# Layer norm 5 and the q, k, v of layer 2 moved from the second thread to the first, stacks in units, maxima in two parts, every layer norm's scale and shift on ScalarE

## The chip, the cores and the metric

The kernel runs on one core of one Trainium2 chip. The metric is the device time of one execution in microseconds (us), and less is better. One execution handles all eight batch entries.

## The reference, cut to what matters

Four layers run one after the other on x of shape (8, 512, 128). Each layer is layer norm, scale and shift, an attention block, a gated residual, then the same again with a feed-forward block. The change touches the layer norms and the two softmax attentions (layers 2 and 3).

```python
for layer in range(4):
    sa, ca, ga, sb, cb, gb = modulation(layer)           # per batch entry and channel
    h = _layernorm(x) * (1 + ca) + sa
    x = x + ga * attn[layer](h)     # 0 linear, 1 rwkv6, 2 causal softmax, 3 full softmax
    h = _layernorm(x) * (1 + cb) + sb
    x = x + gb * ffn[layer](h)      # 0 controller, 1 and 2 experts, 3 mixture of depths
# layer 2's attention: 16 heads of width 8 over all 512 tokens, causal
qkv = x @ w_qkv + b_qkv
attn = softmax(where(causal, einsum('bhqd,bhkd->bhqk', q, k) * scale, -inf))
out = einsum('bhqk,bhkd->bhqd', attn, v) @ w_out + b_out
# layer 3's attention: 8 heads of width 16, no mask, values summed over the heads
xn = _layernorm(x) * gamma + beta
```

## The kernel before, in words

One batch entry is a tile of 128 channels (partitions) by 512 tokens. The work on it is cut into two **threads**. The first thread loads x and runs layers 0 and 1: layer norms 1 to 4, `a0`, `f0`, `a1`, `f1`, ending with `x_pass` (L1281). The second thread runs layers 2 and 3: layer norm 5 (on `x_pass`), `a2`, layer norm 6, `f2`, layer norms 7 and 8, `a3`, layer norm 9, `f3`, ending with the output. The first thread of entry 0 runs alone; then a loop of seven **passes** runs the first thread of entry i+1 beside the second thread of entry i; then the second thread of entry 7 runs alone.

Each engine executes its instructions in one fixed order, and the order in which the two threads alternate on an engine is a table of counts (`ORDER`: so many steps of the second thread, so many of the first). A wait is a semaphore wait of the whole engine, so a step of one thread that is not ready also holds the steps of the other thread behind it on that engine. `WARM` is a second table: at 118 fixed places the second thread issues that many **dummy matmuls** (L382) whose result is never used; they keep TensorE working where it would stand idle. There are 196 of them in a pass, 82 in the first thread alone and 153 in the second thread alone.

A layer norm (L399 to L444) works on halves of 256 tokens: TensorE subtracts the mean (L405), ScalarE squares (L421), TensorE takes the variance (L411), ScalarE takes logarithm and exponential (L427, L431), VectorE multiplies by the result (L438) and then scales and shifts (L441), with a wait between the two.

Softmax attention (L1353 to L1580): VectorE splits q and k into three bf16 parts (L1330 to L1336). TensorE repeats the parts into **stacks** (L1363 in `a2`, L1367 in `a3`), in four rounds that each make two q stacks and two k stacks; ScalarE evicts the q stacks (L1485), VectorE the k stacks (L1539). Then come the steps: scores for the maxima (L1465), maxima on VectorE (L1549 with the causal mask in `a2`, L1552 in `a3`), which after each four steps are written as three bf16 parts (L1561, L1568), turned into rows on TensorE (L1448) and copied on ScalarE (L1506). Seven steps later the scores are made again in transposed form (L1412), less the maximum (L1416), ScalarE takes the exponential (L1497), GpSimd clears the upper triangle in `a2` (L1521), and TensorE multiplies with the values (L1435). The values are spread out head by head on VectorE at step 1 (L1576). The time between the first score product and the first transposed one is called the **fill** below.

## Time and profile before

| | us |
|---|---|
| three timed runs | 3026.83, 3043.81, 3041.31 |
| their median | 3041.31 |
| the profiled execution's own time | 3031.27 |
| its span, first to last instruction | 3029.5 |
| loads and weights, until x of entry 0 is transposed | 74.6 |
| first thread alone, entry 0 | 175.0 |
| one pass, x copied out to x copied out | 351.5 |
| second thread alone, entry 7 | 323.1 |

The span is a sum of four pieces: the setup, the first thread alone, seven passes of which the middle ones agree within 0.2 us, and the second thread alone. TensorE is busy in 86% of the span, VectorE in 63%, ScalarE in 37%, GpSimd in 5%. What a change to a pass is worth counts seven times, what it does to either end once.

### The profile page before, as it was taken

What the parts mean: (1) busy time and instruction counts of PE and PEld (TensorE: products, weight loads), DVE (VectorE), ACT (ScalarE), POOL (GpSimd) and SP (SyncE); (2) the same over time, 40 slices, a digit from 0 to 9 for tenths busy, and PEclk for the clock granted to TensorE, in tenths of its full rate; (3) what the DMA queues carried; (4) which work ended last, traced back from release to release, by engine and by line L of the source; (5) the groups of instructions that cost most, each with busy time, mean ns of one, the idle gap of its engine ahead of it and who ended that gap; (6) DMA issues with size and microseconds to landing.
All of it is one profiled execution on the core that took longest, in us unless ns stands there. A gap on an engine that the chain in (4) does not pass through costs nothing.

```text
span 3029.5 us, 50729 instructions
## 1 busy us (share of the span) xinstructions
PE 2609.6 (86%) x16512; PEld 1264.1 (42%) x16721; DVE 1923.7 (63%) x4826; ACT 1132.4 (37%) x2316; POOL 146.5 (5%) x516
## 2 busy tenths in 40 slices
PE   2778998889998898989988898989989899988876
PEld 2443443535344353534435353443535343442324
DVE  3356567765766767765766757666576657676454
ACT  0223434344243334434243443434344343433231
POOL 0000100011000100001000100002000010002000
PEclk8869899999999999999998999999999999998897
DMA  5000000000000000000000000000000000000000
GB/s 194 4 1 4 2 14 1 5 5 15 0 2 9 1 15 1 1 8 15 1 2 5 5 15 1 1 9 1 15 1 1 5 15 1 2 4 1 14 1 4
DMA packets 19464, 30.49 MB, mean 10 GB/s; under 512 B 3366, under 2 KB 13555, under 8 KB 18548
## 3 DMA queue, kind: packets, MB, share of 16 engines
q1 hardware_dynamic: 19188, 27.01, 2.6%
q8 instruction: 149, 2.44, 0.3%
q14 instruction: 127, 1.04, 0.1%
HBM read 24.91 MB, written 2.10 MB: 9 GB/s over the span
## 4 chain that ended last, share of the span: by engine, by line
PE 67%; DVE 17%; issue 8%; ACT 6%; SPq 1%; DVEq 0%; DMA 0%; ACTq 0%; POOL 0%; POOLq 0%
PE bank L1435 9%; PE bank L382 7%; PE bank L1465 4%; PE bank L1412 3%; PE bank L1416 3%; PE bank L405 3%; PE bank L411 2%; PE bank L635 2%; PE bank L1673 2%; PE bank L1674 2%; DVE small L1552 1%; PE bank L759 1%; PE bank L1179 1%; PE bank L817 1%; PE bank L1367 1%
## 5 line engine op out<-in xcount | busy, mean ns | idle before, releaser
L1497 ACT ACTIVATE wide<-bank 128x512 f32<-128x512 f32 (+3 forms) x768 | 336.8, 488 | 382.9 <-PE bank L1416 381.4
L382 PE MATMUL bank<-stack_rows,identb 128*128 128x512 bf16 x1277 | 353.0, 403 | 10.7 <-issue 8.1
L1435 PE MATMUL bank<-wide 128*64 128x512 f32 (+3 forms) x1536 | 349.3, 533 | 11.6 <-POOL wide L1521 9.3
L1549 DVE CUSTOM_DVE_ANT_0 bank<-bank,const 128x128 f32<-128x128 f32 (+3 forms) x512 | 248.6, 507 | 154.9 <-PE bank L1465 147.3
L1465 PE MATMUL bank<-tiles 128*128 128x512 bf16 (+4 forms) x752 | 218.9, 351 | 91.4 <-ACT max_rows L1506 33.3
L1521 POOL TENSOR_SCALAR_AFFINE_SELECT wide<-wide 128x128 f32<-128x128 f32 x512 | 146.3, 293 | 2663.0 <-ACT wide L1497 2656.5
L1552 DVE TENSOR_REDUCE small<-bank 128x1 f32<-128x512 f32 x256 | 166.6, 685 | 68.8 <-remote 38.8
L382 PEld LDWEIGHTS bank<-stack_rows,identb 128*128 128x128 bf16 x1371 | 137.0, 105 | 172.0 <-issue 64.5
L1412 PE MATMUL bank<-tiles 64*128 64x256 bf16 (+2 forms) x738 | 173.0, 339 | 9.1 <-ACT wide L1497 4.8
L1465 PEld LDWEIGHTS bank<-tiles 64*128 64x128 bf16 (+1 forms) x768 | 60.4, 96 | 275.0 <-issue 92.6
L438 DVE TENSOR_TENSOR sq<-bank,rstd 128x256 f32<-128x256 f32 x144 | 60.6, 421 | 160.3 <-ACT rstd L431 160.3
L421 ACT ACTIVATE sq<-bank 128x256 f32<-128x256 f32 x144 | 52.6, 383 | 286.6 <-PE bank L405 285.1
L1506 ACT ACTIVATE max_rows<-bank 128x512 bf16<-128x512 f32 x96 | 57.3, 597 | 221.3 <-PE bank L1448 221.3
L1416 PE MATMUL bank<-max_rows,minus_max 32*128 32x512 bf16 (+3 forms) x768 | 131.6, 339 | 3.7 <-issue 3.6
L1485 ACT ACTIVATE tiles<-bank 128x512 bf16<-128x512 f32 x128 | 71.3, 597 | 169.0 <-PE bank L1367 100.8
L1539 DVE CAST tiles<-bank 128x512 bf16<-128x512 f32 x128 | 82.5, 686 | 71.1 <-PE bank L1363 44.6
L1435 PEld LDWEIGHTS bank<-wide 128*64 128x64 f32 x1536 | 82.9, 139 | 86.0 <-issue 58.4
L411 PE MATMUL bank<-sq,const 128*128 128x256 f32 x288 | 98.6, 460 | 12.2 <-ACT sq L421 11.8
L1754 ACT ACTIVATE wide<-bank 128x512 f32<-128x512 f32 x64 | 38.2, 597 | 142.9 <-PE bank L1674 142.9
L1412 PEld LDWEIGHTS bank<-tiles 64*128 64x128 bf16 (+1 forms) x768 | 54.2, 96 | 87.6 <-ACT wide L1497 52.6
L1416 PEld LDWEIGHTS bank<-max_rows,minus_max 32*128 32x128 bf16 x768 | 36.2, 91 | 104.8 <-issue 99.1
L411 PEld LDWEIGHTS bank<-sq,const 128*128 128x128 f32 x288 | 55.9, 221 | 56.6 <-ACT sq L421 39.5
(476 smaller groups left out, 4657.2 us busy)
## 6 DMA issues: line engine op xcount, KB each, us to landing
wide<-in_L_ffn_attention_mask SPq DMA_DIRECT2D x8, 1024.0 KB, 5.3
f<-in_L_ffn_f SPq DMA_DIRECT2D x1, 2048.0 KB
f<-in_f_down SPq DMA_DIRECT2D x1, 2048.0 KB
x_tok<-in_L_attn_x SPq DMA_DIRECT2D x8, 256.0 KB, 2.9
out<-tiles SPq DMA_DIRECT2D x8, 256.0 KB, 2.8
tiles<-in_f_raw SPq DMA_DIRECT2D x1, 1728.0 KB
tiles<-in_stack_const SPq DMA_DIRECT2D x1, 1536.0 KB
wide<-in_wmod SPq DMA_DIRECT2D x1, 1536.0 KB
```

The costliest lines, as they stand in the source:

```text
L382: nc.tensor.matmul(ps[bank][:], (zerosb if added else identb)[:], stack_rows[:, 0, 0, :], start=not added, stop=not added, skip_group_chec ...
L405: nc.tensor.matmul(b[v], k("center"), src[:, half_of(v)], start=True, stop=True).then_inc(sem(f"ln_mean{th}"), 1)
L411: nc.tensor.matmul(b[2 + v], mean_m, s[:, half_of(v)], start=True, stop=True).then_inc(sem(f"ln_var{th}"), 1)
L1412: nc.tensor.matmul(ps[T_BANK[half]][:, o:T], k_stack[s][r, 128 * j:128 * j + 128], q_stack[s][r, o:T], start=True, stop=False, tile_positi ...
L1416: nc.tensor.matmul(ps[T_BANK[half]][:, o:T], minus_max[r, :], max_rows[r, p % 2, o:T], start=False, stop=True, tile_position=(r.start, 0), ...
L1435: nc.tensor.matmul(ps[7][64 * half:64 * half + 64, o:T], values[:, c:c + 64], exps[:, (2 * v + half) % 8, o:T], start=v % (steps // 2) == ...
L1465: nc.tensor.matmul(ps[S_BANK[half]][:, 0:L], q_stack[s][r, 128 * i:128 * i + 128], k_stack[s][r, 0:L], start=True, stop=True, tile_positio ...
L1497: nc.scalar.activation(exps[:, e % 8, o:T], ps[T_BANK[half]][:, o:T], ACT.Exp).then_inc(sem("att_exp"), 1)
L1521: nc.gpsimd.affine_select(exps[:, e % 8, o:o + 128], exps[:, e % 8, o:o + 128], [[1, 128]], ALU.is_ge, 0.0, base=0, channel_multiplier=-1) ...
L1539: nc.vector.tensor_copy(k_stack[s], ps[5 + e][:]).then_inc(sem("att_stD"), 1)
L1549: nc.vector.tensor_tensor_reduce(ps[S_BANK[half]][:, 0:L], ps[S_BANK[half]][:, 0:L], k("causal")[:, T - L:T], 1.0, -3.0e38, ALU.add, ALU.m ...
L1552: nc.vector.tensor_reduce(top, ps[S_BANK[half]][:], AX.X, ALU.max).then_inc(sem("att_max"), 1)
```

## The change

- Layer norm 5, the q, k and v products of layer 2 and the split into parts leave the second thread and stand at the end of the first (`qkv2_pe`, `qkv2_act`, `qkv2_dve`). The parts and v get buffers of their own, in the first thread's `w[9]` to `w[11]` and `state`, with waits that keep the first thread from writing there too early.
- The stacks are made in two units for each round (one q stack with one k stack), and each unit waits for its own evictions alone.
- The maxima are written as two bf16 parts, not three.
- The spreading of the values of layer 2 (L1576) goes from VectorE to GpSimd, from SBUF; ScalarE copies v there first.
- In all nine layer norms the scale and shift is an `Identity` activation on ScalarE, after VectorE's product.
- The output's transposed copy goes to `X2` instead of `u[0]`, and the wait for its store moves accordingly.
- `ORDER` and `WARM` hold other numbers. A pass now has 131 dummy matmuls, the first thread alone 107, the second alone 164. ScalarE loads its table of functions 10 times in a pass, 8 before.

```diff
 WARM = {
-    "beside": [2, 6, 0, 5, 2, 5, 8, 2, 0, 1, 1, 6, 3, 8, 4, 1, 1, 0, 0, 0, 0, 0, 0, 0, 0, 0, 0, 0, 1, 2, 2, 0, 0, 0, 1, 2, 1, 0, 2, 0, 1, 0, 0,
+    "beside": [0, 0, 2, 2, 2, 1, 0, 0, 2, 1, 2, 5, 0, 0, 2, 0, 1, 2, 0, 0, 1, 0, 2, 0, 0, 0, 0, 0, 0, 0, 0, 2, 0, 0, 2, 1, 0, 0, 0, 0, 0, 0, 0,
...
             for v in range(2):
                 yield
+                act.wait_ge(sem(f"ln_norm{th}"), at(it, f"ln_norm{th}", 2 * n - 1 + v))
+                i = nc.scalar.activation(dst[:, half_of(v)], s[:, half_of(v)], ACT.Identity, scale=scale, bias=bias)
+            i.then_inc(sem(f"ln_h{th}"), 1)
...
-                nc.vector.tensor_tensor(s[:, half_of(v)], b[v], r[:, half_of(v)], ALU.mult).then_inc(sem(own), 1)
-                yield
-                dve.wait_ge(sem(own), step(it, own))
-                i = nc.vector.tensor_scalar(dst[:, half_of(v)], s[:, half_of(v)], scale, bias, ALU.mult, ALU.add)
-            i.then_inc(sem(f"ln_h{th}"), 1)
+                nc.vector.tensor_tensor(s[:, half_of(v)], b[v], r[:, half_of(v)], ALU.mult).then_inc(sem(f"ln_norm{th}"), 1)
...
+        def qkv2_dve(dve, it):
+            yield
+            dve.wait_ge(sem("a2_q"), at(it, "a2_q"))
+            nc.vector.tensor_scalar(sq[:], ps[0][:], vec("bq2"), 1.0 / np.sqrt(8.0), ALU.add, ALU.mult)
+            yield
+            dve.wait_ge(sem("a2_k"), at(it, "a2_k"))
+            nc.vector.tensor_scalar(rstd[:], ps[1][:], vec("bk2"), None, ALU.add).then_inc(sem("vector1"), 1)
+            yield
+            dve.wait_ge(sem("vector1"), step(it, "vector1"))
+            yield from att_parts_dve(dve, it, "a2_parts", "vector1", q2_part, k2_part, sq[:], rstd[:])
...
-                if causal:
-                    for which in range(2):
-                        if b >= 1:
-                            evicted = ("att_stA", "att_stD")[which]
-                            yield
-                            pe.wait_ge(sem(evicted), at(it, evicted, 8 * a + 2 * b))
-                        for j in range(3):
-                            stacked(which, b, j)
-                else:
+                    pe.wait_ge(sem(("a2_parts", "a3_parts")[a]), at(it, ("a2_parts", "a3_parts")[a]))
+                for unit in range(2):
                     if b >= 1:
                         yield
-                        pe.wait_ge(sem("att_stA"), at(it, "att_stA", 8 * a + 2 * b))
-                        pe.wait_ge(sem("att_stD"), at(it, "att_stD", 8 * a + 2 * b))
+                        pe.wait_ge(sem("att_stA"), at(it, "att_stA", 8 * a + 2 * b - 1 + unit))
+                        pe.wait_ge(sem("att_stD"), at(it, "att_stD", 8 * a + 2 * b - 1 + unit))
                     for j in range(3):
-                        for which in range(2):
-                            stacked(which, b, j)
+                        stacked(0, b, unit, j)
+                        stacked(1, b, 1 - unit, j)
...
         def a2_pool(pool, it):
+            pool.wait_ge(sem("a2_vt"), at(it, "a2_vt"))
+            pool.wait_ge(sem("att_stQ"), at(it, "att_stQ", 1))
+            pool.sem_inc(sem("pool_waited"), 1)
+            for par in range(2):
+                i = nc.gpsimd.tensor_tensor(*masked_values(4, par, k("head8"), v2), ALU.mult)
+            i.then_inc(sem("a2_vc"), 1)
...
-                    for e in range(3):
+                    for e in range(2):
...
-                if n == 1:
+                if n == 1 and not causal:
...
+            yield from ln_pe(pe, it, 1, 5, x_pass, "x_passed", 1, "ln5")
+            yield from qkv2_pe(pe, it)
...
-            yield from ln_pe(pe, it, 2, 1, x_pass, "x_passed", 1, "ln5")
```

What the change does to the order shows at three places. The first is TensorE at the start of a pass, before: the first rows are layer norm 5, the x of the other entry, and q of layer 2 (L1604).

```order
L2426 UNCONDITIONAL_BRANCH
L2426 ISA
L405 MATMUL bank<-x_pass,const 128x256 x2
L382 MATMUL bank<-stack_rows,identb 128x512 x2
L410 ISA
L411 MATMUL bank<-sq,const 128x256
L410 REGISTER_ALU
L411 MATMUL bank<-sq,const 128x256
L382 MATMUL bank<-stack_rows,identb 128x512 x6
L459 ISA
L461 MATMUL bank<-const,x_tok 128x128 x4
L1600 MATMUL bank<-bias_parts,onesb 128x512
```

The same place in the changed kernel. A pass opens with the stacks of layer 2 (L1405), behind the wait for the parts (the ISA row).

```order
L2452 UNCONDITIONAL_BRANCH
L383 MATMUL bank<-stack_rows,identb 128x512 x4
L1419 ISA
L1405 MATMUL bank<-tiles,stack_rows 64x512 x24
L461 REGISTER_ALU
L462 ISA
L464 MATMUL bank<-const,x_tok 128x128 x4
L1423 REGISTER_ALU
L1405 MATMUL bank<-tiles,stack_rows 64x512 x12
```

Layer norm 5 and its dummies are gone from here. The second place is TensorE at the end of a pass in the changed kernel, after the product (L2061) that ends the last feed-forward.

```order
L2066 MATMUL bank<-tiles 128x512
L411 REGISTER_ALU
L412 MATMUL bank<-sq,const 128x256
L383 MATMUL bank<-stack_rows,identb 128x512 x2
L2070 REGISTER_ALU
L2072 MATMUL bank<-const,X 128x128 x4
L1301 REGISTER_ALU
L1302 MATMUL bank<-hp,wqkv 128x512
L1303 MATMUL bank<-hp,wqkv 128x512
L1305 MATMUL bank<-bias_parts,onesb 128x512
L1308 MATMUL bank<-wqkv,hp 128x128 x4
```

The variance of layer norm 5 (L412) now stands between the scatter of the second thread (L2066) and its last transposes (L2072); the q, k and v products come behind the transposes. The third place is ScalarE in the middle of `f2`, before: the table of functions is loaded once ahead of the tanh of the experts (L1754).

```order
L1746 ACTIVATE tiles<-bank 128x512 x2
L427 ACTIVATE rstd<-bank,const 128x256
L431 ACTIVATE rstd<-rstd 128x256 x2
L375 ACT_TABLE_LOAD
L1751 REGISTER_ALU
L1754 ACTIVATE wide<-bank 128x512
```

And in the changed kernel (L1779 is the tanh).

```order
L422 ACTIVATE sq<-bank 128x256 x2
L376 ACT_TABLE_LOAD
L1779 ACTIVATE wide<-bank 128x512
L371 ACT_TABLE_LOAD
L427 REGISTER_ALU
L428 ACTIVATE rstd<-bank,const 128x256 x2
L432 ACTIVATE rstd<-rstd 128x256 x2
L436 ACTIVATE hp<-sq,mod_now 128x256 x2
L376 ACT_TABLE_LOAD
L1779 ACTIVATE wide<-bank 128x512
```

The first thread's layer norm 3 moved in between the first and the second tanh, with two loads of the table.

## Rows read from the trace of the kernel before

**Rows 1.** The page: busy time and share of the span of each engine.

```profile
PE 2609.6 (86%) x16512; PEld 1264.1 (42%) x16721; DVE 1923.7 (63%) x4826; ACT 1132.4 (37%) x2316; POOL 146.5 (5%) x516
```

**Rows 2.** Windows: first thread alone, third pass, second alone; us, busy, clock, DMA.

```profile
74.60:249.60 175.00, 126.44 (x920) 74.67 (x928) 73.90 (x155) 45.80 (x87) 0.00 (x0) 0.78 0.01 2
953.50:1305.00 351.50, 317.67 (x2049) 153.01 (x2075) 236.80 (x594) 140.83 (x290) 18.29 (x64) 0.95 0.02 6
2706.40:3029.50 323.10, 245.94 (x1167) 103.38 (x1186) 168.45 (x439) 98.26 (x203) 18.28 (x64) 0.86 0.02 6
```

**Rows 3.** Windows, dummy matmuls (L382) alone, the third pass: PE, PEld, clock.

```profile
953.50:1305.00 351.50, 49.92 (x177) 18.81 (x196) 0.95 0.02 6
```

**Rows 4.** Timeline, first pass's end, second's start: start, us, engine, line, [idle <-releaser].

```profile
596.28 1.09 PE L2038 MATMUL bank<-w,tiles 128*64 128x128 f32 x8 [0.80 <-DVE tiles L2266]
...
601.02 0.75 DVE L1281 SCALAR_TENSOR_TENSOR x_pass<-bank,mod_now,X 128x512 f32<-128x512 f32 x1
...
604.98 1.30 PE L405 MATMUL bank<-x_pass,const 128*128 128x256 f32 x4 [3.28 <-issue]
605.53 0.17 DVE L1846 COPY mod_now<-mods 128x12 f32 x1 [3.76 <-issue]
...
622.07 1.49 PE L1363 MATMUL bank<-tiles,stack_rows 32*64 32x512 bf16 x24
```

**Rows 5.** Timeline, second thread alone: layer norm 5 to the first stacks.

```profile
2706.31 1.13 PE L405 MATMUL bank<-x_pass,const 128*128 128x256 f32 x4
...
2710.42 0.42 DVE L438 TENSOR_TENSOR sq<-bank,rstd 128x256 f32<-128x256 f32 x1 [3.77 <-ACT rstd L431]
...
2711.67 0.41 DVE L441 TENSOR_SCALAR h<-sq,mod_now 128x256 f32<-128x256 f32 x1
...
2712.14 1.12 PE L1604 MATMUL bank<-h,wqkv 128*128 128x512 f32 x2 [1.36 <-DVE h L441]
...
2720.01 1.49 PE L1363 MATMUL bank<-tiles,stack_rows 32*64 32x512 bf16 x24 [3.27 <-DVE tiles L1331]
```

**Rows 6.** Timeline, the fill of `a2` in the second pass.

```profile
633.30 0.23 PE L1465 MATMUL bank<-tiles 64*128 64x128 bf16 x2 [1.47 <-DVE tiles L1539]
...
635.47 2.35 DVE L1576 TENSOR_TENSOR wide<-bank,const 128x1024 f32<-128x1024 f32 x2
...
641.08 0.17 DVE L1568 TENSOR_TENSOR small<-small,max_part 128x8 f32<-128x8 f32 x1
...
644.87 0.54 PE L1412 MATMUL bank<-tiles 64*128 64x512 bf16 x2
```

**Rows 7.** Timeline, `a3`: first stacks and first score product, second pass.

```profile
812.19 0.82 PE L1367 MATMUL bank<-tiles,stack_rows 32*128 32x512 bf16 x12 [1.12 <-DVE tiles L1331]
...
823.12 0.60 PE L1465 MATMUL bank<-tiles 128*128 128x512 bf16 x2 [1.65 <-ACT tiles L1485]
```

**Rows 8.** Windows of the second pass: the turn, `f2`, `a3`'s stacks.

```profile
605.00:622.00 17.00, 15.89 (x62) 8.97 (x64) 10.17 (x23) 7.78 (x15) 0.00 (x0) 0.90 0.06 17
735.50:787.00 51.50, 50.73 (x161) 24.12 (x165) 37.48 (x79) 11.50 (x22) 0.00 (x0) 1.00 0.00 0
812.00:822.00 10.00, 6.76 (x53) 1.91 (x54) 6.78 (x15) 3.77 (x8) 0.00 (x0) 0.66 0.00 0
```

**Rows 9.** Groups by form, one pass: names, count | busy us, mean ns | idle before.

```profile
L441 DVE TENSOR_SCALAR hp<-sq,mod_now 128x256 f32<-128x256 f32 x8 | 3.3, 414 | 0.2
...
L427 ACT ACTIVATE rstd<-bank,const 128x256 f32<-128x256 f32 x18 | 8.3, 473 | 4.2 <-PE bank L411 4.1
...
L421 ACT ACTIVATE sq<-bank 128x256 f32<-128x256 f32 x18 | 6.6, 383 | 31.5 <-PE bank L405 31.2
L370 ACT ACT_TABLE_LOAD x4 | 5.1, 1283 | 0.1
```

**Rows 10.** Timeline: first stacks of the first pass.

```profile
266.52 1.49 PE L1363 MATMUL bank<-tiles,stack_rows 32*64 32x512 bf16 x24
```

**Rows 11.** Groups by form, GpSimd, one pass.

```profile
L1521 POOL TENSOR_SCALAR_AFFINE_SELECT wide<-wide 128x128 f32<-128x128 f32 x64 | 18.3, 293 | 333.1 <-ACT wide L1497 332.3
```

265 lines of the change are left out of this document (136 added, 129 removed), and 18 rows, old and new, of tables (ORDER, WARM).

## The prediction, made before the changed kernel ran

> **What bounds the kernel now.** I read the page first: no engine is at its peak, but TensorE is busy in 86% of the span, more than any other [rows 1]. Then the windows: the seven passes of 351.5 us hold four fifths of the time, so what counts is a pass. The second thread needs 323.1 us when it runs alone, the first 175.0 [rows 2]. Side by side they need 28 us more than the second by itself. So a pass is the second thread's chain of dependent work, with the first thread in its gaps. TensorE's 317.7 busy us are not all work: 49.9 us of them are dummy matmuls [rows 2, 3]. Real work is 317.7 - 49.9 = 267.8 us, and 351.5 - 267.8 = 83.7 us of a pass are dummies or idle. A shorter second chain can therefore shorten a pass by more than ten us before TensorE's real work stops it. The reader should see two things in the timeline: at the turn of a pass, x_pass is ready at 601.77 and the first stack starts at 622.07 [rows 4]; all in between is layer norm 5, q, k, v and the parts, with the loop's own turn (3.28 us on TensorE, 3.76 on VectorE).
>
> **The change, part by part, for one pass.**
>
> *A. The turn.* Before, the product that ends the last feed-forward starts at 596.28 and the first stack at 622.07: 25.8 us [rows 4]. Now x_pass is written earlier, in VectorE's idle time during the second thread's tanh, and layer norm 5 runs beside the end of f3. The undisturbed chain is in the last pass, where nothing runs beside it: mean product 2706.31, q product 2712.14, first stack 2720.01 [rows 5], so 5.8 us to q and 7.9 us from q to the stack. Only the first part overlaps the second thread, since q, k and v stand on TensorE behind the last transposes, and VectorE reaches layer norm 5's product behind the last update of X. By the order the new sequence is: mean product, then the product that was at 596.28 (now about 1.1 later, as x_pass takes 0.75 us of VectorE and the mean product 1.1 of TensorE ahead of it). From there to the last update of X it took 601.02 - 596.28 = 4.7 us and takes so again; VectorE's two halves at 0.42 and ScalarE's half add 1.3; then 7.9 to the stack. Sum 1.1 + 4.7 + 1.3 + 7.9 = 15.0 against 25.8: **10.7 us saved**. TensorE's and ScalarE's turn of the loop lie under the parts on VectorE, so they cost nothing; VectorE's own turn (3.76) now comes between the parts and the first eviction of a k stack, about 2.3 us of it uncovered; it is in B. Ends: 8 (tail delayed by both threads on VectorE) to 12.
>
> *B. Stacks of a2.* From first stack to first score product it took 633.30 - 622.07 = 11.2 us [rows 4, 6]. A round's 24 matmuls take 1.49 us [rows 4]; with units half of them run under the other unit's eviction, 0.75 in each of the three later rounds, 2.3 in all. VectorE's turn of the loop costs 2.3 here. **0**, ends -1 to +2.
>
> *C. Fill of a2.* 644.87 - 633.30 = 11.6 us [rows 6], in which VectorE runs almost without gaps, so what leaves it shortens the fill: the two value products, 2.35 us, and one rest and one cast of the maxima, some 0.17 each [rows 6]. One half of the next entry's layer norm 1 (0.42) now stands in it among the maxima. 2.35 + 0.35 - 0.42 is 2.3, with the two waits saved **2.4 us**, ends 1.5 to 2.8. GpSimd does the value products instead. No row shows that operation there; its nearest row is 293 ns for 128 elements a partition [rows 11], so 1024 are at most eight times that, 2.3 us, and both 4.7. It starts at the first q stack and is needed some 20 us later: hidden. If that cover were gone it would cost its 4.7 once a pass. Behind the fill one part less for each of the other maxima gives nothing that I can see: only TensorE's turned rows wait for it.
>
> *D. Layer norms 6 to 9, on the second chain.* Before: product, scale, product, scale on VectorE, 2710.42 to 2712.08 = 1.66 us [rows 5]. After: two products, with ScalarE's first half starting behind the first. What an Identity with a scale and a shift from memory costs no row shows. One such operand makes 473 ns of 383 [rows 9], so I take 473 + 90 = 563 for two; VectorE's scale takes 414 [rows 9]. Chain: 0.42 + 0.05 + two of 0.56 less an overlap of some 0.1 = 1.5. Saved 0.2 each, **0.8 us** for four, ends -0.6 (no overlap, other ScalarE work ahead) to +1.6. The Trainium skill (ScalarE: Activation LUTs, Rules for kernel authors) says that multiplications and additions belong on VectorE, not ScalarE, and its section What ACT_TABLE_LOAD costs gives 186 ns + 0.833 ns per element and about 93 ns for each such operand. From that page the estimate is 585 ns an instruction; by that rule alone each layer norm loses 0.3 us and D is -1.4. The trace agrees with the price of one operand (473 against 383 ns), but here the halves run side by side, which the rule doesn't count.
>
> *E. Stacks of a3.* 823.12 - 812.19 = 10.9 us [rows 7] at a granted clock of 0.66, TensorE busy in 6.8 of 10 us [rows 8]. Here the wait is for both evictions before either pair is filled; with units the same 2.3 go, a little more at the low clock, 2.5, and 0.3 with the third part. **2.8 us saved**, ends 1 to 3.8.
>
> *F. What is paid.* ScalarE loads two more tables in f2, 2 x 1.28 us [rows 9], and layer norm 3 stands between the first and second tanh; f2 keeps TensorE busy in 50.7 of 51.5 us [rows 8], so ScalarE has slack there. The first thread's real work is the same, but what stood at the turn must stand elsewhere, partly in f2, which has no room. **-1.3**, ends 0 and -8.1: the 2.6 of the tables, and 5.5 if the turn's work of the next entry all lengthens f2 (TensorE's 15.9 busy us in the turn's 17 [rows 8], less 28 dummies at 0.254, less q, k and v at 1.12 each [rows 5]).
>
> Sum: 10.7 + 0 + 2.4 + 0.8 + 2.8 - 1.3 = **15.4 us a pass**. A second way to the same number: the 196 dummies took 49.9 us, 0.254 each (the trace records 177 of them); 65 fewer are 16.5 us if TensorE's real work and idle time stay as they are.
>
> Ends of the span. The first stack of the first pass started at 266.52 [rows 10], with x and layer norm 1 of the next entry between; now the chain ahead of it is free of them but for the layer norms: about 4 us less. Behind the last first stack (2720.01) come stacks, fill, layer norms and a3 once more without the first thread: about 8 us less. Total 7 x 15.4 + 12 = 120 us. From the profiled execution's own 3031.3 (span 3029.5 and 1.8 around it) that gives 2911; from the median of the three timed runs, 10 us higher, 2921. I write 2914, as the three runs lie on both sides.
>
> **The rivals.**
>
> 1. *The tail doesn't overlap.* Layer norm 5 waits for the end of f3 after all, because VectorE's and ScalarE's orders tie them. Then the stack starts 13.4 us (2706.31 to 2720.01, less layer norm's 0.3) behind 601.77, at 615.2 instead of 622.07: A is 6.9, not 10.7. A pass gives 11.6, the total 93: **2940**. For it: VectorE has layer norm 5's product behind the update of X. Against it: the square, variance, logarithm and exponential are not tied.
>
> 2. *The displaced work is paid in f2.* F at its end of 8.1 instead of 1.3: a pass gives 15.4 - 6.8 = 8.6, the total 72: **2962**. For it: f2 is full [rows 8]. Against it: the same work left the attention steps.
>
> 3. *Idle goes as well.* TensorE's other 34 idle us of a pass (351.5 - 317.7) shrink too, since VectorE has some 10 us less to do: at 7 us, 22 a pass, total 168: **2866**. Against it: few of those waits are VectorE's alone.
>
> 4. *Slower: the clock falls.* Granted clock is 0.95 in a pass and 0.86 where the second thread is alone with TensorE busy in 246 of 323 us [rows 2]; in a3's stacks, where it idles a third of the time, 0.66 [rows 8]. With 65 dummies less, a whole pass might get 0.86: 267.8 x (0.95/0.86 - 1) = 28 us more, less 15.4: 12.6 slower a pass, 88 less 12 at the ends: **3110**. It decides below a clock of 0.90, where 267.8 x (0.95/0.90 - 1) = 15 eats the gain. Against it: dummies went where waits went, and TensorE's share of real work rises from 76% to 80%. The Trainium skill (TensorE: Matmul & The Clock Gate, Part 1) says that the engine's default is the throttled state and only activity releases it; by that rule this rival comes about if the removed dummies leave gaps. The row at 0.66 agrees that idle stretches are throttled here.
>
> **How the numbers follow.** Forecast 0.52; rival 1 0.13, rival 2 0.13, rival 3 0.13, rival 4 0.05; 0.04 for rivals 1 and 2 together with the low ends of B to E (6.9 - 1 + 1.5 - 0.6 + 1 - 8.1 = -0.3 a pass, and some 8 at the ends: within 0.5%). The forecast's own width is about 30 us either way. Range 2860 to 2970: it holds the forecast and rivals 1 to 3 and leaves out the last two and some of the edges. 0.5% is 15 us, about what a measurement of this kernel tells from no change. Faster 0.90, same 0.04, slower 0.06.
>
> **What would show it.** Passes near 336 us in the windows; the turn, from the feed-forward's last product to the first stack, near 15 us; TensorE waiting there for the last cast of the parts; the fill near 9 us with no value product on VectorE; the granted clock still 0.94 or more. A turn near 19 is rival 1, an f2 longer by 5 us rival 2, a clock below 0.90 rival 4. I am wrong if the stages outside the turn grow by what the turn saves.

## The result

The changed kernel takes 2993.64 us (median of four runs, 2987.57 to 3002.04) against 3037.16 us before (four runs, 3026.83 to 3043.81): ratio 0.987, 95% interval 0.983 to 0.991. It is faster, but by 44 us and not by the 120 forecast. 2914 us was the forecast and 2860 to 2970 the range; the result lies above it.

The busy times of the profiled execution (2987.57 us, span 2985.5), to be read against [rows 1]:

```profile
PE 2609.0 (87%) x16302; PEld 1274.8 (43%) x16302; DVE 1835.9 (61%) x4474; ACT 1235.1 (41%) x2482; POOL 191.3 (6%) x532
```

The windows view of two passes, first stack of `a2` to first stack of `a2`: the third pass and one of the last three. Columns as in [rows 2]; PEclk is the third number from the end.

```profile
967.20:1315.40 348.20, 317.08 (x2014) 155.08 (x2018) 226.53 (x550) 153.88 (x310) 24.03 (x66) 0.91 0.02 6
2005.00:2346.30 341.30, 309.99 (x2010) 151.03 (x2010) 226.20 (x550) 154.04 (x310) 24.13 (x66) 0.94 0.02 6
```

Four passes take 348.2 us and then three 341.4, where 336 was forecast. TensorE is as busy as before, 317 us, although its dummies fell by 12 us (37.9 us of them recorded in the third pass against 49.9 [rows 3]): its real work takes some 11 us longer. The granted clock fell from 0.95 [rows 2] to 0.91 in the long passes.

The turn did what was forecast. The timeline of TensorE at the end of the third pass, from the feed-forward's last product (L2061) to the first stack (L1405):

```profile
1301.34 1.09 PE L2061 MATMUL bank<-w,tiles 128*64 128x128 f32 x8
...
1305.90 0.66 PE L2072 MATMUL bank<-const,X 128*128 128x128 f32 x4 [0.51 <-DVE X L2309]
1307.41 1.12 PE L1302 MATMUL bank<-hp,wqkv 128*128 128x512 f32 x2 [0.86 <-ACT hp L436]
...
1311.34 1.02 PE L383 MATMUL bank<-stack_rows,identb 128*128 128x512 bf16 x4 [0.84 <-issue]
1315.35 2.77 PE L1405 MATMUL bank<-tiles,stack_rows 32*64 32x512 bf16 x24 [2.99 <-DVE tiles L1373]
```

1301.34 to 1315.35 is 14.0 us against 25.8 before [rows 4]; TensorE waits for the last cast of the parts, as foretold. So the loss is elsewhere. The next table gives one pass by stages, from the starts of each stage's first matmul in the timelines: before (the pass that starts in [rows 4], so with the turn at its end, 25.5 us), after, and, ahead of the experiments, e9, which is the changed kernel with nothing but dummies added. f3 is counted from the first product behind the attention of a3.

| stage | before | after, long pass | e9 |
|---|---|---|---|
| stacks of a2 | 11.2 | 13.4 | 13.3 |
| fill of a2 | 11.6 | 10.8 | 10.8 |
| steps of a2 | 81.9 | 72.2 | 72.3 |
| a2 out to f2's gate | 8.8 | 9.7 | 9.7 |
| f2's gate to its first expert | 16.3 | 25.9 | 19.7 |
| experts of f2, to the start of the last product | 38.0 | 38.1 | 38.0 |
| from there to a3's first stack | 22.3 | 23.2 | 23.2 |
| a3's first stack to the start of f3 | 72.4 | 76.4 | 69.8 |
| f3 to its last product | 63.3 | 64.5 | 63.6 |
| turn | 25.5 | 14.0 | 14.1 |

Two stages have grown most, f2's gate by 9.6 us and a3 by 4.0. Their windows in the third pass, then a3 in a short pass:

```profile
1073.30:1099.20 25.90, 22.78 (x106) 16.26 (x106) 11.71 (x39) 5.69 (x9) 0.00 (x0) 0.74 0.00 0
1160.50:1236.90 76.40, 73.40 (x682) 30.60 (x683) 45.85 (x94) 34.93 (x66) 0.00 (x0) 0.80 0.00 1
2198.20:2268.90 70.70, 67.78 (x682) 27.83 (x683) 45.80 (x94) 35.10 (x66) 0.00 (x0) 0.88 0.01 1
```

and the same two stages of the kernel before, in its third pass:

```profile
1086.80:1103.20 16.40, 15.62 (x82) 9.95 (x85) 11.51 (x40) 4.16 (x11) 0.00 (x0) 1.00 0.00 1
1163.50:1236.10 72.60, 63.76 (x688) 26.00 (x697) 49.85 (x110) 36.53 (x68) 0.00 (x0) 0.93 0.01 1
```

The reader is to see the clock: 1.00 became 0.74, 0.93 became 0.80. In a3 TensorE does no more instructions than before (682 against 688), is busy 10 us longer with them, and has almost no idle left to take that up. What stands ahead of each fall shows in four rows from the waits of TensorE in the third pass (what waited, for what, us in total, times, longest):

```profile
PE bank L1405 <- DVE tiles L1373: 6.2, 2, 3.2
...
PE bank L1409 <- DVE tiles L1373: 2.2, 1, 2.2
...
PE bank L1712 <- DVE small L1804: 2.0, 1, 2.0
...
PE bank L1409 <- DVE tiles L1589: 0.9, 1, 0.9
```

L1405 makes the stacks of a2, L1712 is in f2's gate, L1409 makes the stacks of a3. In one-microsecond windows the fall and the recovery at a3 stand 30 us apart, with TensorE busy throughout:

```profile
1166.20:1167.20 1.00, 1.00 (x10) 0.25 (x6) 1.00 (x4) 0.95 (x2) 0.00 (x0) 0.77 0.00 0
1167.20:1168.20 1.00, 1.00 (x4) 0.13 (x2) 1.00 (x4) 0.67 (x2) 0.00 (x0) 0.50 0.00 0
1196.20:1197.20 1.00, 1.00 (x4) 0.01 (x2) 0.07 (x1) 0.91 (x2) 0.00 (x0) 0.50 0.05 16
1197.20:1198.20 1.00, 1.00 (x4) 0.11 (x2) 0.09 (x1) 0.00 (x0) 0.00 (x0) 0.87 0.00 0
```

### The profile page after: what moved, and what is told of

It is laid out like the page before. It is cut to its first block, busy times and chain, and to the rows that moved or that the text cites. A ratio compares the mean times of both kernels' runs of the same rounds, so it can differ in the third digit from the quotient of the medians.

```text
span 2985.5 us, 49636 instructions
## 1 busy us (share of the span) xinstructions
PE 2609.0 (87%) x16302; PEld 1274.8 (43%) x16302; DVE 1835.9 (61%) x4474; ACT 1235.1 (41%) x2482; POOL 191.3 (6%) x532
## 4 chain that ended last, share of the span: by engine, by line
PE 70%; DVE 15%; ACT 7%; issue 6%; SPq 1%; DVEq 0%; DMA 0%; ACTq 0%
PE bank L1471 10%; PE bank L1502 5%; PE bank L383 5%; PE bank L1446 4%; PE bank L1450 3%; PE bank L406 3%; PE bank L412 2%; PE bank L1698 2%; PE bank L1699 2%; PE bank L658 2%; PE bank L1409 2%; PE bank L638 1%; PE bank L1694 1%; PE bank L1405 1%; PE bank L1695 1%
## 5 line engine op out<-in xcount | busy, mean ns | idle before, releaser
L1536 ACT ACTIVATE wide<-bank 128x512 f32<-128x512 f32 (+3 forms) x768 | 337.3, 489 | 330.6 <-PE bank L1450 329.8
L1599 DVE CUSTOM_DVE_ANT_0 bank<-bank,const 128x128 f32<-128x128 f32 (+3 forms) x512 | 249.5, 507 | 173.0 <-PE bank L1502 162.0
L1471 PE MATMUL bank<-wide 128*64 128x512 f32 (+3 forms) x1536 | 341.6, 519 | 8.9 <-issue 8.9
L383 PE MATMUL bank<-stack_rows,identb 128*128 128x512 bf16 x1054 | 301.7, 412 | 9.1 <-issue 5.5
L1502 PE MATMUL bank<-tiles 128*128 128x512 bf16 (+4 forms) x768 | 220.3, 360 | 36.1 <-DVE small L1599 16.5
L1446 PE MATMUL bank<-tiles 128*128 128x512 bf16 (+4 forms) x768 | 185.3, 337 | 9.3 <-ACT wide L1536 6.6
L1571 POOL TENSOR_SCALAR_AFFINE_SELECT wide<-wide 128x128 f32<-128x128 f32 x512 | 154.1, 309 | 529.4 <-ACT wide L1536 523.3
L1563 POOL TENSOR_TENSOR wide<-state,const 128x1024 f32<-128x1024 f32 x16 | 37.0, 2332 | 2050.3 <-PE bank L1405 2050.3
L383 PEld LDWEIGHTS bank<-stack_rows,identb 128*128 128x128 bf16 x1054 | 102.1, 105 | 149.1 <-issue 71.8
L1502 PEld LDWEIGHTS bank<-tiles 64*128 64x128 bf16 (+1 forms) x768 | 58.0, 97 | 208.8 <-DVE small L1599 80.3
L1839 DVE SCALAR_TENSOR_TENSOR wide<-wide,bank 128x512 f32<-128x512 f32 x64 | 43.8, 685 | 85.4 <-ACT wide L1779 84.5
L1405 PE MATMUL bank<-tiles,stack_rows 32*64 32x512 bf16 x768 | 65.2, 475 | 35.6 <-DVE tiles L1373 25.1
L412 PE MATMUL bank<-sq,const 128*128 128x256 f32 x288 | 91.2, 425 | 5.7 <-ACT sq L422 5.2
L1582 DVE COPY tiles<-bank 32x512 f32<-32x512 f32 x64 | 43.9, 685 | 84.4 <-PE bank L1471 83.9
```

Of the source, the lines that this page charges most:

```text
L383: nc.tensor.matmul(ps[bank][:], (zerosb if added else identb)[:], stack_rows[:, 0, 0, :], start=not added, stop=not added, skip_group_chec ...
L412: nc.tensor.matmul(b[2 + v], mean_m, s[:, half_of(v)], start=True, stop=True).then_inc(sem(f"ln_var{th}"), 1)
L1405: i = nc.tensor.matmul(o[64 * half:64 * half + 64, :], stack_rows[r, j, 0, c:c + 64], parts[a][which][j][r], start=(j == 0), stop=(j == 2) ...
L1446: nc.tensor.matmul(ps[T_BANK[half]][:, o:T], k_stack[s][r, 128 * j:128 * j + 128], q_stack[s][r, o:T], start=True, stop=False, tile_positi ...
L1471: nc.tensor.matmul(ps[7][64 * half:64 * half + 64, o:T], values[:, c:c + 64], exps[:, (2 * v + half) % 8, o:T], start=v % (steps // 2) == ...
L1502: nc.tensor.matmul(ps[S_BANK[half]][:, 0:L], q_stack[s][r, 128 * i:128 * i + 128], k_stack[s][r, 0:L], start=True, stop=True, tile_positio ...
```

## The experiments

The theory from the traces (K): the change does what it says, but the new order leaves gaps in which TensorE idles for 1 to 3 us where dummies stood, and behind them the clock drops to half for up to 30 us. The rivals: the displaced work of the first thread is what lengthens f2 and a3 (W), or ScalarE and GpSimd cost more than thought. All ratios are to the kernel before, timed beside it on the same chip.

### One gap at a time: e1, e2, e3

e1 changes the first four entries of `WARM`, e2 adds a line in `f2_pe`, e3 changes the four entries ahead of a3's stacks; of the table's rows only the entries that change are shown.

```diff
-    "beside": [0, 0, 2, 2,
+    "beside": [4, 4, 4, 4,
...
             yield
+            warm_now(7, 0 if isinstance(it, int) else 8)
             pe.wait_ge(sem("f2_rows"), at(it, "f2_rows"))
...
-               3, 8, 4, 3,
+               8, 8, 6, 5,
```

> The changed kernel with 16 dummy multiplications instead of 4 ahead of the first stack of a2 (the 12 more fill the 2.99 us that TensorE idled there for the last cast of parts; one takes 0.254 us at the full clock). In the changed kernel the granted clock falls to 0.50 at this place and the a2 stacks take 13.4 us where they took 11.2 before. Theory K (the clock fell since the dummies that stood there were taken out): the clock stays at or near 1.00 over the first 7 us after the first stack, the stacks take 11 to 11.5 us again, a pass becomes about 2 us shorter, 12 to 16 us in all. Theory W (the stacks are late for other reasons, the displaced work among them): the clock may rise but the first score comes as late, within 0.5 us a pass; if the dummies run past the last cast, the pass is up to 1 us longer.

> The changed kernel with 8 dummy multiplications in the 2.00 us in which TensorE idled for the rows of f2's gate (between the first thread's f0 work and the turned rows). Gate to first expert step took 25.9 us at a mean clock of 0.74 there, 16.3 us at 1.00 before. Theory K: the half clock that begins 4 us behind that idle (16 us of it) goes or is cut short, the stage takes 19 to 22 us, a pass gets 4 to 7 us shorter, 28 to 49 in all. Theory W (f0's products, displaced into this stage, are what lengthened it; the clock costs little): the stage stays within 1.5 us of 25.9 us.

> The changed kernel with 27 dummy multiplications instead of 18 ahead of the first stack of a3 (9 more fill the 2.18 us that TensorE idled there). In the changed kernel the half clock lasts 31 us from there in four passes of 348.2 us and about 16 us in three of 341.4. Theory K: with the idle filled the fall is put off or shortened in every pass, none of the seven is longer than 342 us, 27 us (four times 6.8) or more in all. Theory W: the clock falls as before, because what fills the stretch behind the stacks is many small products of the first thread and not the idle ahead of it; passes of both lengths remain, the sum of the passes within 10 us.

Measured: e1 3000.57 us (0.988, 0.983 to 0.994), the stacks 12.8 us instead of 13.4, at a mean clock of 0.87 instead of 0.69, and the passes 348 as before: W in its numbers. e2 2951.40 us (0.972, 0.966 to 0.977): the stage behind the gate in one window,

```profile
1740.80:1760.50 19.70, 18.01 (x113) 12.80 (x113) 11.71 (x39) 5.77 (x9) 0.00 (x0) 1.00 0.00 0
```

19.7 us at 1.00 instead of 25.9 at 0.74. Eight products whose result nobody reads save 6.2 us: K at this place. What is left over 16.3 us before, 3.4 us, goes with displaced work: TensorE's real work in the stage is 14.5 busy us (18.0 less 3.5 of dummies) against 10.9 before (15.6 less 4.7), both at 1.00. e3 2998.33 us (0.988, 0.983 to 0.994): six of seven passes at 348.2; the gap is filled and the clock falls at the same moment all the same, 199.5 us into the pass. So at a3 that gap alone is not the cause, as W said; W's reason for it, the small products behind the stacks, does not hold either, as e9 and e16 show.

### What holds the clock down at a3: e5, e11, e9

e5 and e11 are e2 with more, or no, dummies between and behind a3's stacks; e9 is e2 and e3 with eight dummies more in the waits for the second round of stacks.

```diff
-    2, 0, 2, 0, 4, 1, 1, 0, 0,
+    4, 3, 4, 3, 4, 3, 3, 6, 3,
```

```diff
-    2, 0, 2, 0, 4, 1, 1, 0, 0,
+    0, 0, 0, 0, 0, 0, 0, 0, 0,
```

```diff
                     if b >= 1:
                         yield
+                        warm_now(7, 4 if a == 1 and b == 1 and not isinstance(it, int) else 0, True)
                         pe.wait_ge(sem("att_stA"), at(it, "att_stA", 8 * a + 2 * b - 1 + unit))
```

> The kernel of e2 (8 dummies in front of f2's turned rows) with 33 dummy multiplications between and behind the stacks of a3 instead of 10; the kernel before has 20 there. In e2 a pass takes 341.4 us with the half clock for some 30 us from 9 us behind a3's first stack on, while TensorE is busy all the time, most of it with a1's products of 64 x 64 and 64 x 32, which stand there now in place of dummies of 128 x 512. Theory K (many full-size products bring the clock back, small ones don't): the half clock ends some 12 us earlier, first stack of a3 to f3's start falls from 75.5 to about 70 us, as in the quick passes of the changed kernel (70.6), a pass takes 335 to 338 us, 25 to 45 us less than e2 in all. Theory S (the stretch is set by the work in it, at either clock): the 23 more dummies cost 0.25 to 0.5 us each where TensorE has no room, 6 to 11 us a pass more than e2, up to 75 us in all.

> The kernel of e2 without the 10 dummies between and behind a3's stacks (e5 was the same with 33 in their place: the half clock ended 12 us earlier, and the stage from a3's first stack to f3's start still took 78.6 us instead of 75.5). Theory S (TensorE has no room there at the half clock, each dummy costs about 0.45 us of the stage): the stage takes 71 to 73 us, a pass 337 to 339 us, 17 to 31 us in all. Theory K (fewer full-size products leave the clock at 0.50 for longer): the stage takes 76 us or more, a pass 342 us or more.

> The kernel of e2 with 27 dummies instead of 18 ahead of a3's first stack (as e3) and 8 more in the waits for the second round of stacks (0.89 and 0.58 us of idle), so that TensorE hardly idles from a3's q on. In e2 the granted clock falls some 3 us behind a3's first stack and comes back 30 us later or more; in e3 filling the first gap alone did not put the fall off. Theory I (idle makes it fall): without any idle the clock stays at 1.00 through the stacks and the first stack of a3 to f3's start takes 66 to 71 us instead of 75.5, a pass 333 to 337 us. Theory N (the narrow products do it: 32 rows of the array in the stacks, 64 x 64 and 64 x 32 in a1's behind them): it falls within 3 us of where it fell, the stage takes 75 us or more, a pass 341 us or more.

Measured: e5 2977.91 us (0.984, 0.980 to 0.988), e11 2951.93 us (0.973, 0.967 to 0.979). In e5 the half clock does end earlier than in e2, mostly by 7 us (213 us into the pass instead of 220), but the 23 dummies cost more than that gives: passes of 344.8 us, the stage 78.5 instead of 75.5. In e11, without dummies, the passes are first 337.9, as S said, and then 341.3, as in e2, and the total is e2's. Dummies among work that already keeps TensorE busy didn't pay here. e9 takes **2907.59 us** (0.958, 0.952 to 0.964), with passes of 334.0 to 334.7:

```profile
1275.90:1610.40 334.50, 300.95 (x2016) 147.99 (x2039) 226.23 (x550) 154.28 (x310) 24.12 (x66) 0.97 0.02 6
1463.00:1532.80 69.80, 63.26 (x680) 27.18 (x690) 45.58 (x94) 35.22 (x66) 0.00 (x0) 0.95 0.01 2
```

The clock in a3 is 0.95 instead of 0.80, and TensorE needs 63.3 busy us instead of 73.4: theory I. The timeline at a3's stacks shows why e3 had not been enough: with the gap of 2.18 us filled, those of 0.89 and 0.58 us behind it had to go too (no run fills these alone), and the next that remains is the 2.00 us ahead of the first score (L1503):

```profile
1462.98 0.84 PE L1409 MATMUL bank<-tiles,stack_rows 32*128 32x512 bf16 x12 [0.24 <-DVE tiles L1373]
1463.76 1.04 PE L383 MATMUL bank<-stack_rows,zerosb 128*128 128x512 bf16 x4
1464.72 0.82 PE L1409 MATMUL bank<-tiles,stack_rows 32*128 32x512 bf16 x6
1465.48 1.47 PE L383 MATMUL bank<-stack_rows,zerosb 128*128 128x512 bf16 x6
...
1474.95 0.59 PE L1503 MATMUL bank<-tiles 128*128 128x512 bf16 x2 [2.00 <-DVE tiles L1590]
1475.47 0.69 PE L839 MATMUL bank<-tiles 64*128 64x64 f32 x2
```

L839 takes 0.69 us there, behind the gap, where the clock is at half, and 0.43 ahead of it.

### Is it the change, or would any order gain: e14, e7

e14 is the kernel before with a3's gaps filled likewise; e7 is the kernel before without the dummies at the turn and at f2's gate.

```diff
-    8, 0, 2, 2,
+    12, 6, 5, 4,
```

```diff
-    "beside": [2, 6, 0, 5, 2, 5, 8,
+    "beside": [0, 0, 0, 0, 0, 0, 0,
...
-    2, 4, 2, 1, 3, 7,
+    0, 0, 0, 0, 0, 0,
```

> The kernel before with the gaps at a3's stacks filled in the same way: 4 dummies more ahead of the first stack and 13 more ahead of the second, third and fourth rounds. This asks whether what e9 gained belongs to the change. There the granted clock is at 0.60 to 0.74 for 12 us behind a3's first stack, the stage from it to f3's start takes 72.4 us, a pass 351.4 us. Theory C (the fillings cure what the change brought in; the order before had its dummies where it needed them): within 3.5 us a pass, within 25 us in all, so the change is worth nearly what the prediction said once the clock is held. Theory B (both orders gain the same): 7 us a pass less, 45 to 50 us in all, and the change is worth 85 us less than e9 shows against the kernel before.

> The kernel before without the 28 dummies ahead of and between the first stacks of a2 and without the 19 dummies at f2's gate: 47 fewer a pass, 12 us at the full clock. Theory K (they held the clock): the clock falls to 0.50 at the a2 stacks (11.2 us, becoming 13 or more) and behind the gate (16.3 us, becoming 20 or more); each pass takes 4 to 10 us longer, 28 to 70 us in all. Theory S (they fill idle and do nothing that lasts): each pass within 1 us of 351.3 us, or shorter by what of them stood on the path, up to 3 us a pass.

Measured: e14 3018.37 us (0.996, 0.994 to 0.998). A pass, and a3 in it:

```profile
1320.60:1668.40 347.80, 319.32 (x2095) 153.72 (x2098) 236.53 (x594) 141.05 (x289) 18.39 (x64) 0.97 0.02 6
1510.10:1581.40 71.30, 65.20 (x708) 26.71 (x708) 49.71 (x110) 36.56 (x68) 0.00 (x0) 0.98 0.01 2
```

The clock at a3 rises to 0.98 there as well, but it had been 0.93 and the stage gains 1 us: theory C. The fillings give the order before 9 us and the new one 86. By the two ratios (0.958 and 0.996) the change is worth some 116 us once these places are filled in both orders, about what was forecast; the fall in the steps of a2 that the order before has of its own is left in e14. e7 3053.44 us (1.006, 1.003 to 1.010), some 22 us, less than K's 28: the stacks take 11.5 to 13.0 us and the stage behind the gate 17.0 to 18.2, but the passes are between 344.1 and 357.7 us and four of the seven stay at 351.3 us or below. So it isn't the number of dummies that counts: 47 taken out of the order before cost 22 us, and 25 put into the new one gained 86.

### Are the places independent, and what is left: e15, e16, e13

e15 is e9 without the gate's line. e16 is e9 with the last gap at a3 filled. e13 is e16 with f3's gap filled, e1's and e6's tables and e10's wait.

```diff
                 yield
+                warm_now(7, 8 if a == 1 and n == 0 and not isinstance(it, int) else 0, True)
                 if 0 <= n - LAG < steps:
```

```diff
+            warm_now(7, 0 if isinstance(it, int) else 10)
             pe.wait_ge(sem("f3_hot"), at(it, "f3_hot"))
```

> The kernel of e9 without the 8 dummies at f2's gate, so with a3's gaps filled alone. e2, with the gate alone, takes 341.4 us a pass and e9, with both, 334.5; the changed kernel 348.2 or 341.4. If the two falls are independent: the stage of a3 as in e9 (69.9 us), the stage behind the gate as in the changed kernel (25.9 us), a pass 341 to 342 us, 2952 to 2962 us in all. If the fall at the gate decides what comes at a3: a pass of 348 us, 2994 us or more.

> The kernel of e9 with 8 dummies more, in the 2.00 us of idle ahead of a3's first score: the last gap of that place. In e9 the clock falls 12.8 us behind a3's first stack and stays at 0.50 for 8 us. Theory I: it doesn't fall there, the stage from a3's first stack to f3's start takes 64 to 68 us instead of 69.9, a pass 329 to 332 us, 18 to 40 us in all. Rival: at the full clock this stage isn't TensorE's, the wait for VectorE's evictions and maxima sets it, and it stays at 69 us or more, a pass within 1 us of 334.5.

> The kernel of e9 with five things more: 8 dummies in the 2.00 us of idle ahead of a3's first score (the one gap that e9 left there), 10 in the 3.07 us ahead of f3's gathered tokens, 12 in the 2.99 us ahead of a2's first stack, GpSimd's product as late as in e10, and the dummies of the first thread alone as in e6. e9 takes 2907.6 us at 334.5 us a pass, with the clock at 0.50 for some 6 us at the turn and 10 us at a3, and below 1.00 at f3. Theory I (idle ahead of it makes each fall): the falls go, 2 to 8 us less a pass, and 4 to 6 us less in the first thread alone: 2840 to 2890 us. Rival: what is left falls at the narrow products whatever stands ahead, and a pass stays at 334 to 335 us: 2897 to 2908 us.

Measured: e15 2964.03 us (0.979, 0.974 to 0.984), passes of 341.1 to 341.5, the stage behind the gate 25.9 us at 0.74, a3 70.3 us: the two places are independent. e16 2916.22 us (0.962, 0.957 to 0.967): in every other pass a3 runs at the full clock throughout,

```profile
1466.80:1533.90 67.10, 64.06 (x697) 26.38 (x697) 45.23 (x93) 35.19 (x66) 0.00 (x0) 1.00 0.01 2
1801.00:1873.30 72.30, 69.62 (x698) 28.51 (x698) 45.54 (x95) 35.19 (x66) 0.00 (x0) 0.91 0.01 2
```

with the same narrow products of 32 and 64 rows in it, so these alone don't make the clock fall. But the other passes still fall, later, and what the good ones gain is given back in f3, where the clock then falls: passes of 334.9 and 337.5 us, no gain in the total. e13 takes **2879.80 us** (0.952, 0.947 to 0.956), passes of 327.3 to 330.6, as theory I said, and beats both kernels; which of its five additions gave how much was not parted:

```profile
1251.80:1580.10 328.30, 306.31 (x2065) 147.82 (x2065) 222.94 (x550) 154.26 (x310) 24.16 (x66) 0.99 0.02 6
```

### The parts of the change by themselves: e4, e8, e10, e6, e12

e4 puts every scale and shift back on VectorE:

```diff
-                nc.vector.tensor_tensor(s[:, half_of(v)], b[v], r[:, half_of(v)], ALU.mult).then_inc(sem(f"ln_norm{th}"), 1)
+                nc.vector.tensor_tensor(s[:, half_of(v)], b[v], r[:, half_of(v)], ALU.mult).then_inc(sem(own), 1)
+                dve.wait_ge(sem(own), step(it, own))
+                i = nc.vector.tensor_scalar(dst[:, half_of(v)], s[:, half_of(v)], scale, bias, ALU.mult, ALU.add)
```

> The changed kernel with the scale and shift of every layer norm back on VectorE, in the place of the product before it, and the order otherwise kept. On ScalarE one takes 593 ns in the trace, on VectorE 414 ns before. Theory P (the prediction: the ScalarE form overlaps with VectorE's next product and frees VectorE for about 0.8 us per pass in the layer norms of the second thread): the passes become 0.5 to 3 us longer, 4 to 20 us in all. Rival: the two forms end together, 419+593+593 = 1605 ns against 4 x 415 = 1660 ns a layer norm, and VectorE has room: within 4 us in all. Rival K2: whatever it does to the layer norms, it moves the idle of TensorE, and the time follows the number of passes with the long half-clock stretch, 6.8 us each.

Measured: 3023.48 us (0.997, 0.994 to 0.999), 30 us more than the changed kernel, passes of 351.5 and 348.4. Layer norms 7 and 8 together, from f2's last product to a3's q, take 14.5 us instead of 14.0: 0.25 each, 0.2 were predicted. That is a small part of the 4.3 us a pass. The rest is not on these layer norms: the fill takes 11.4 us instead of 10.8, and a3 78.8 instead of 76.4 or 70.6. The total is in K2's reach, since the passes moved by one of the steps described at the end.

e8 puts the value product of `a2` back on VectorE, and e10 lets GpSimd's wait for the third stack:

```diff
-                if n == 1 and not causal:
+                if n == 1:
```

```diff
-            pool.wait_ge(sem("att_stQ"), at(it, "att_stQ", 1))
+            pool.wait_ge(sem("att_stQ"), at(it, "att_stQ", 3))
```

> The changed kernel with the masked value product of a2 back on VectorE (two instructions of about 1.18 us) in the fill, where the kernel before has it, in place of GpSimd's two of 2.33 us. The fill takes 10.7 us in the changed kernel and 11.6 before; the prediction took 2.35 us for this. Theory P: the fill becomes 2 to 2.5 us longer, 14 to 18 us in all. Rival: VectorE has slack between its maxima there and the first value product of the pass waits for something else anyway: the fill becomes up to 1 us longer and the total stays within 7 us, unless the series of 341.4 and 348.2 us changes.

> The changed kernel with GpSimd's masked value product of a2 waiting for the third stack instead of the first, some 3 us later. In the changed kernel the two copies of 12 and 14 columns at the start of a pass take 1.95 and 1.55 us on VectorE and end with GpSimd's two products (2.33 us each); with the product on VectorE (e8) the same copies take 0.17 and 0.16 us, and the first score comes 11.1 us behind the first stack and not 13.4. Theory G (the copies are shut out while GpSimd reads): the copies are back at 0.2 us, the first score at 11.0 to 11.5 us, and as GpSimd's product now lies beside casts out of the banks, which took 0.68 us either way, the first value product's T comes at 22 us instead of 24.2; 2 us a pass, 10 to 18 us in all. Rival: what ends the fill is set elsewhere (e8 had its first score early too and its T product at 24.3): T stays at 24 us, the total within 5 us unless the series of passes changes.

Measured: e8 2985.33 us (0.985, 0.981 to 0.989). The fill became 2.4 us longer, as P said, but the stacks became 2.3 us shorter, and T, the first transposed score product of the pass, starts at 24.3 us, 24.2 before. So the total did not rise, as P had it; it is 8 us less, with two more passes of 341.4. The timeline of VectorE and GpSimd behind the first stack in the changed kernel, then of VectorE in e10:

```profile
1317.52 1.95 DVE L1871 COPY mod_now<-mods 128x12 f32 x1 [2.22 <-issue]
1319.60 0.69 DVE L1589 CAST tiles<-bank 128x512 bf16<-128x512 f32 x1
1320.21 1.55 DVE L470 COPY mod_now<-mods 128x14 f32 x1
1317.11 4.62 POOL L1563 TENSOR_TENSOR wide<-state,const 128x1024 f32<-128x1024 f32 x2 [256.70 <-PE bank L1405]
```

```profile
1649.03 0.18 DVE L1871 COPY mod_now<-mods 128x12 f32 x1 [2.31 <-issue]
1649.33 0.69 DVE L1589 CAST tiles<-bank 128x512 bf16<-128x512 f32 x1
1649.94 0.17 DVE L470 COPY mod_now<-mods 128x14 f32 x1
```

A copy of 12 columns took 1.95 us; it ended when GpSimd's first product ended. The casts between, out of a bank, took 0.69 either way. With the product held back to the third stack the copies take 0.18 and 0.17, the first score comes at 11.1 us instead of 13.4 and T at 21.9 instead of 24.2: theory G, the whole 2.2 us. And yet e10 takes 2998.75 us (0.989, 0.982 to 0.995), with five of seven passes at 348 (one takes 334.8): in them the gate's stage took 27.5 us instead of 25.9, the rest was given back behind it. In those passes the gain ahead of a fall of the clock did not arrive.

e6 gives the first thread alone the dummies of before (the `"first"` list, its first 132 entries).

> The changed kernel with the dummies of the first thread alone as the kernel before has them, at the same places, TensorE's order of work being the same there up to the end of f1. x_pass is written at 256.3 us in the changed kernel, at 249.3 us before. Theory K: the 7 us come from the clock of this stage, by the places of its dummies; x_pass comes 4 to 7 us earlier than in the changed kernel. Theory L: they come from the scale and shift on ScalarE (four layer norms, each on the path here with nothing beside it) and from the wait of VectorE for it; x_pass stays within 2 us of 256.3 us. Behind it, the passes may fall into the series of 341.4 or of 348.2 us: that part of the difference is no answer to this question.

> The changed kernel with the 8 dummies of e2, GpSimd's product as late as in e10, and the dummies of the first thread alone as in e6. If the three are independent: e2's 2951 us, less 4 us in the first thread alone, less 0 to 15 us for the product: 2932 to 2947 us, ratio 0.966 to 0.972 to the kernel before. If a series of quick or slow passes decides instead: up to 2965 us.

Measured: e6 2993.22 us (0.988, 0.984 to 0.992): x_pass is written at 252.4 us instead of 256.3, so the dummies are 3.9 of the 7.0 us that this stage had lost (249.3 before), a little under K's range; that the rest is L's was not tried. e12, e2 with e6 and e10, takes 2923.49 us (0.965, 0.958 to 0.971), passes of 334.6 to 341.2: more than the three one by one. With f2's clock held, the gain of e10 arrives, in most passes.

## Why the prediction was wrong

The steps, in their order, by a long pass of the changed kernel:

- **A, the turn**: 10.7 forecast (its terms give 10.8), 11.5 measured (25.5 to 14.0). Right, and by the mechanism given. Rival 1 is out.
- **B, stacks of a2**: 0 forecast, +2.2 measured. The step that failed is in C: "hidden" was said of GpSimd's product, which shut out two small copies on VectorE ahead of the k evictions. The price of the product was right (2 x 2.33 us, its upper bound 4.7). With the copies free, in e10, B is -0.1. The Trainium skill (SBUF — State Buffer, Who interferes with whom) says it: VectorE and GpSimd share one pair of ports as an exclusive lock, and a VectorE copy that uses the pair blocks for the whole of GpSimd's instruction. The trace agrees: 1.95 us for a copy of 0.17, and none for casts out of a bank. It was not weighed in the prediction, and should have been: the change puts a long GpSimd instruction beside such a copy.
- **C, fill of a2**: 2.4 forecast, 0.8 measured. The fill before and after, second and third pass:

  ```profile
  633.30:644.90 11.60, 9.14 (x45) 3.64 (x47) 10.18 (x35) 0.60 (x1) 0.00 (x0) 1.00 0.00 0
  980.60:991.30 10.70, 8.01 (x35) 2.96 (x35) 7.08 (x30) 6.36 (x12) 0.00 (x0) 1.00 0.00 1
  ```

  The price of the value products was right: with them back on VectorE the fill is 2.4 us longer (e8). But 1.6 us were lost again. VectorE, which ran almost without gaps, is busy 7.08 of 10.7 us now and waits for the rest. One of these waits the change added itself: VectorE stops in the fill for layer norm 1's scale on ScalarE, 0.9 us a pass. It stands in the list of who waited for the scale (L436), at the group of the maxima (L1599; us, times):

  ```profile
  DVE bank L1599: 6.4, 7
  ```

  This wait stands in the difference of the sources, and the sum has no term for it. e4 takes it out and puts the scales on VectorE, and there the fill takes 11.4 us. What the other waits cost is open.
- **D**: 0.2 us a layer norm forecast, 0.25 measured by e4 on 7 and 8. An Identity took 583 to 604 ns (563 forecast). The other bound in the prediction, 0.3 us lost by each, is out.
- **E, stacks of a3**: 2.8 forecast, nothing gained. By the prediction's own measure, first stack to first score, 10.9 us before [rows 7] became 11.3 in a long pass, 12.4 in a short one and 12.0 in e9 and e16. In the third pass:

  ```profile
  1160.44 0.84 PE L1409 MATMUL bank<-tiles,stack_rows 32*128 32x512 bf16 x12 [2.18 <-DVE tiles L1373]
  ...
  1171.73 0.61 PE L1502 MATMUL bank<-tiles 128*128 128x512 bf16 x1
  ```

  The step took the rounds' waits for what sets this stage. In e9, where the rounds hardly wait, the last stack ends 8.9 us behind the first, and TensorE then idles 2.00 us for VectorE's last cast of a k stack (L1590, in the timeline above). The clock isn't it either: e16 has 12.0 at 1.00. The order before, with its gaps filled, took 9.5 (e14).
- **F, paid**: 1.3 forecast, ends 0 and 8.1. The two loads of tables cost nothing that shows (experts 38.0 and 38.1). f2's gate lost 9.6 us, of which 6.2 are the clock (e2) and 3.4 displaced work, about half of rival 2's price. Against that the steps of a2 gained 9.7 us, which no term had. The steps before and after, second and third pass:

  ```profile
  644.90:726.80 81.90, 76.18 (x546) 32.29 (x549) 49.39 (x167) 39.98 (x93) 18.29 (x64) 0.94 0.01 2
  991.30:1063.60 72.30, 69.57 (x460) 26.65 (x460) 47.87 (x155) 38.50 (x93) 19.41 (x64) 1.00 0.01 2
  ```

  Work had left them, as rival 2's "against" says (460 products for 546), and a fall of the clock that the order before has here is gone. In the first pass before, the same steps took 85.7 us at 0.88; from 85.7 at 0.88 and 81.9 at 0.94 an estimate for 1.00 is 78, so some 4 of the 9.7 us are the clock.
- **Ends**: 12 forecast, 7.3 measured. Behind the last first stack 11.7 us were gained (309.5 to 297.8; 8 forecast), but that stack's forerunner, the first stack of the first pass, came 4.4 us later (270.9 against 266.5 [rows 10]) and not 4 earlier: the first thread alone was made 7 us longer, 3.9 of them by its dummies (e6).

The step that decided it is the treatment of the clock. The prediction priced rival 4 by the mean clock of a pass (decides below 0.90), gave it 0.05, and wrote against it that dummies went where waits went. The second way to the sum took 65 dummies of 0.254 us as pure gain. Both look at a pass as a whole. The clock falls by places: 0.50 for some 14 us behind f2's gate and for 17 to 31 us at a3, 0.91 as a mean, and each of these stretches lies on the path, since TensorE is busy all through it. The middle of the fall at a3:

```profile
1169.90:1192.20 22.30, 22.30 (x222) 12.87 (x222) 14.47 (x29) 5.63 (x12) 0.00 (x0) 0.50 0.01 2
```

Of 15.4 us a pass, some 13 were lost there in the long passes (6.2 at the gate and 6.6 at a3, after against e9) and 7 in the short ones, 72 us over the seven passes, which missed the forecast by 71. e9 is the proof by addition: 25 dummies more a pass at two places, and the passes take 334.5 us, where the prediction's sum said 336, and the kernel 2907.6 us, where it said 2914. That the gaps were free was wrong.

That e9 comes so near to the sum is luck in good part. In e9's passes A to E bring 9.4 us (11.4 - 2.1 + 0.8 + 0.4 - 1.1, D by layer norms 7 and 8) where 16.7 were forecast, and what was paid elsewhere is 5.9 instead of 1.3; the steps of a2 and a3 behind their first scores, which no term had, gained 9.6 and 3.7. The second way confirmed nothing either: its 0.254 us divides the time of 177 recorded dummies by 196, and by it e9, with 40 dummies less than the kernel before, would be 10 us a pass shorter, not 16.8.

The Trainium skill's rule, cited there (TensorE: Matmul & The Clock Gate, Part 1), that the throttled state is the default and only activity releases it, speaks for rival 4 by places, and the trace agrees (25.9 us at 0.74 becoming 19.7 at 1.00). But activity did not release it soon: the row above is 22.3 busy us of 22.3, all at 0.50. The prediction had the rule and the row at 0.66 in hand and applied them to an average.

What stays open: which idle, how long and how near, is enough for a fall. In e3 a filled gap of 2.2 us changed nothing, with gaps of 0.9 and 0.6 us left behind it; in e16 the clock held at a3 in every other pass of the same program.

## What to carry to other kernels

Price the clock place by place: list each stretch where TensorE waits ahead of work that keeps it busy (here gaps of 0.9 us and less, left behind a filled one, were enough in e3), and put into the sum what that work takes at half the clock; filler that is removed there is not a gain. When a change misses its forecast, fill the gaps with work that nobody reads before undoing any part: here 25 dummies told in one run that the order was good. Compare a sum with the result term by term, also where the total agrees. Before moving an instruction to GpSimd, look for small SBUF copies on VectorE beside it, and for the new waits that stand in another engine's queue.
